# Rewriting the last attention unit of a transformer block: merged tiles into the denominators, four projections between the scores

## What was changed

For the unit before the last, GpSimd no longer adds the merged key tiles 1 and 3 to the sum in tile 4. TensorE instead multiplies each with the matrix of ones ("e"), ahead of "D", which then adds to what they left in the bank. ScalarE overwrites those two key tiles once "e" has read them, where it waited for GpSimd's addition. `LAST_ORDER` now puts the products of the first left tile behind the first three scores, and those of three more tiles between the scores, so that four left tiles instead of two are projected in the unit. The splitting of the first left tile by ScalarE and GpSimd moves into the unit before. The other engines' tails are put in an order to match: the moments of the first MLP chunk are taken inside the unit, apart from the normalised rows, and so three small tiles move to memory that is always kept; the block's transposes come two and one tiles earlier; a Gelu of one column is put right behind the square root; and in the first MLP chunk ScalarE takes a tile's Gelu before it splits the next weight piece, not after. One weight load of the tail is issued in the MLP loop instead.

```diff
@@ -60,8 +60,8 @@
     PROJ_LAG = PER_B + 1
 
 
-    LAST_ORDER = ("sssVVsJsJsJsJs" "sssVdVdsJsJsJsJs" "sssVdVdsJsJsJsJs" "sssVdVdDsJsJsJsJs"
-                  "JJJJJJJJVdVd")
+
+    LAST_ORDER = ("sss" + "J" * 12 + "sVVee" + "sJsJsJsJVdD" + "sJsJsJsJVd" * 6 + "J" * 8 + "Vd")
     LEFT = list(range(NU - 1 - PROJ_LAG, B * KT))
     HB = 2
     NPC = KM // HB
@@ -116,6 +116,10 @@
         cols = keep("cols", [P, 64])
         ln_scale = keep("ln_scale", [P, 2, KD, B])
         ln_shift = keep("ln_shift", [P, 2, KD, B])
+        stats2 = keep("stats2", [P, TT, 6])
+        moments2 = keep("moments2", [P, TT, 2])
+        inv_std2 = keep("inv_std2", [P, TT])
+        gelu_probe = keep("gelu_probe", [P, 1])
 
         s1 = Region()
         x_bufs = [s1(f"x_in{i}", [P, TT, D]) for i in range(2)]
@@ -218,9 +222,6 @@
         work = [s3(f"work{i}", [P, CH]) for i in range(2)]
         g_parts = [s3(f"g_parts{i}", [P, 2, CH], fp32r) for i in range(3)]
         rows3 = s3("rows3", [P, 4, D])
-        stats2 = s3("stats2", [P, TT, 6])
-        moments2 = s3("moments2", [P, TT, 2])
-        inv_std2 = s3("inv_std2", [P, TT])
         square_sum = s3("square_sum", [P, TT])
         wproj_region.close()
         project_region.close()
@@ -264,6 +265,7 @@
         dve_neghi = sem("dve_neghi")
         pe_st, act_exp, pe_pv, act_weighted = (sem("pe_st"), sem("act_exp"), sem("pe_pv"),
                                                sem("act_weighted"))
+        pe_merged = sem("pe_merged")
         pool_sum, pe_den, dve_turned, dve_recip, dve_spread, dve_attn = (
             sem("pool_sum"), sem("pe_den"), sem("dve_turned"), sem("dve_recip"),
             sem("dve_spread"), sem("dve_attn"))
@@ -328,9 +330,13 @@
         SUMS = ([int(w) for w, before in POOL_STEPS if w.isdigit() and not before]
                 + [int(w) for w, before in POOL_STEPS if w.isdigit() and before])
 
+
+        MERGED = [to for _, to in PAIRS.values()]
+        LAST_SUMS = [kt for kt in SUMS if kt not in MERGED]
+
         def sums_done(u, kt):
 
-            return len(SUMS) * u + SUMS.index(kt) + 1
+            return len(SUMS) * u + (LAST_SUMS if u == NU - 2 else SUMS).index(kt) + 1
 
 
 
@@ -1160,10 +1166,10 @@
                 pe.wait_ge(dve_gated, u - PROJ_LAG + 1)
             elif u:
                 pe.wait_ge(dve_attn, u)
-            pe.wait_ge(pool_sum, len(SUMS) * (u + 1))
+            pe.wait_ge(pool_sum, sums_done(u, (LAST_SUMS if u == NU - 2 else SUMS)[-1]))
             for h in range(GH):
                 i = pe.matmul(psum[h * HD:(h + 1) * HD, DEN_BANK, :], ones[:, :],
-                              probs(u, KT - ROTATING)[:, h, :], start=True, stop=True)
+                              probs(u, KT - ROTATING)[:, h, :], start=u < NU - 2, stop=True)
             i.then_inc(pe_den, 1)
 
         def pe_project_product(pe, n, bank, m):
@@ -1255,7 +1261,9 @@
                     act.wait_ge(pool_sum, sums_done(u - 1, before))
             else:
                 act.wait_ge(pe_pv, KT * (u - 1) + kt + 1)
-                if kt % 2:
+                if kt % 2 and u == NU - 1:
+                    act.wait_ge(pe_merged, MERGED.index(kt) + 1)
+                elif kt % 2:
                     act.wait_ge(pool_sum, sums_done(u - 1, kt))
                 else:
                     act.wait_ge(a_pair["AB"[kt // 2]], 16 * u)
@@ -1282,6 +1290,8 @@
                         act_weigh(act, u - 1)
                     elif what == "a" and tile >= 0:
                         act_project(act, tile)
+                        if u == NU - 2:
+                            act_project(act, LEFT[0])
 
 
 
@@ -1411,6 +1421,8 @@
                     elif what == "l":
                         if u - PROJ_LAG >= 0:
                             pool_project(pool, u - PROJ_LAG)
+                        if u == NU - 2:
+                            pool_project(pool, LEFT[0])
                     else:
                         pool_add(pool, v, int(what))
 
@@ -1493,20 +1505,32 @@
                 load_weights(sp, m)
 
         def sp_tail(sp):
-            for tile in range(LEFT[0] - 1, LEFT[2]):
+            for tile in range(LEFT[0] - 1, LEFT[4]):
                 store_gated(sp, tile)
 
             sp.wait_ge(pe_den, NU)
             sp.wait_ge(act_weighted, NU)
-            sp.wait_ge(pe_proj2, LEFT[2])
+            sp.wait_ge(pe_proj2, LEFT[4])
             load_rows3(sp, 0)
             loaded = 3
-            for n, tile in enumerate(LEFT[2:], 2):
+            for n, tile in enumerate(LEFT[4:], 4):
                 store_gated(sp, tile)
-                if n in (4, 5, 7, 8, 9):
+                if n in (4, 5, 7, 9):
                     load_weights(sp, loaded)
                     loaded += 1
             return TAIL_SPLITS, loaded
+
+        def pe_merged_denominators(pe, n):
+
+            u = NU - 2
+            if n == 0:
+
+                pe.wait_ge(dve_gated, LEFT[0])
+            pe.wait_ge(a_pair["AB"[n]], 16 * (u + 1))
+            for h in range(GH):
+                i = pe.matmul(psum[h * HD:(h + 1) * HD, DEN_BANK, :], ones[:, :],
+                              probs(u, MERGED[n])[:, h, :], start=n == 0, stop=False)
+            i.then_inc(pe_merged, 1)
 
         def pe_last_denominators(pe, kt):
             if kt == 0:
@@ -1520,7 +1544,7 @@
 
         def pe_tail(pe):
             u = NU - 1
-            scores, values, dens, products = 0, 0, 0, 0
+            scores, values, merged, dens, products = 0, 0, 0, 0, 0
             for what in LAST_ORDER:
                 if what == "s":
                     pe_score(pe, u, *divmod(scores, GH))
@@ -1531,56 +1555,63 @@
                     else:
                         pe_values(pe, u - 1, values - PV_LAG + KT)
                     values += 1
+                elif what == "e":
+                    pe_merged_denominators(pe, merged)
+                    merged += 1
                 elif what == "D":
                     pe_denominators(pe, u - 1)
                 elif what == "d":
                     pe_last_denominators(pe, dens)
                     dens += 1
                 elif what == "J":
-                    if products == 0:
-                        pe.wait_ge(dve_smax, ALL_MAXIMA)
                     n, m = divmod(products, 3 * KD)
+                    if m == 0:
+                        pe_wait_left_bank(pe, n)
                     pe_project_product(pe, LEFT[n], left_bank(LEFT[n]), m)
                     products += 1
-            for n, tile in enumerate(LEFT[2:], 2):
-                if n == 2:
-                    pe.wait_ge(dve_attn, NU - 1)
-                else:
-                    pe.wait_ge(dve_gated, tile - 2)
+            for n, tile in enumerate(LEFT[4:], 4):
+                pe_wait_left_bank(pe, n)
                 pe_project(pe, tile, left_bank(tile))
-                if n in (7, 8):
-                    pe_transpose_h(pe, 0, (2 * n - 14, 2 * n - 13))
+                if n in (5, 7):
+                    pe_transpose_h(pe, 0, (n - 5, n - 4))
+
+        def pe_wait_left_bank(pe, n):
+            if n < 2:
+                pe.wait_ge(dve_smax, ALL_MAXIMA)
+            elif n == 2:
+                pe.wait_ge(dve_attn, NU - 1)
+            else:
+                pe.wait_ge(dve_gated, LEFT[n - 3] + 1)
 
         def act_tail(act):
             u = NU - 1
-            act_project(act, LEFT[0])
             scores, values = 0, 0
             for what in LAST_ORDER:
                 if what == "s":
                     act_exponential(act, u, *divmod(scores, GH))
                     scores += 1
-                    if scores == 16:
-                        act_project(act, LEFT[1])
+                    if scores in (3, 14, 24, 32):
+                        act_project(act, LEFT[1 + (3, 14, 24, 32).index(scores)])
                 elif what == "V":
                     values += 1
                     if values == PV_LAG:
                         act_weigh(act, u - 1)
-            act_project(act, LEFT[2])
-            act_project(act, LEFT[3])
+            act_project(act, LEFT[5])
+            act_sqrt_mlp(act, 0)
+
+            act.wait_ge(act_sqrt2, 1)
+            act.activation(gelu_probe[:, :], inv_std2[:, 0:1], ACT.Gelu)
             act_weigh(act, u)
-            for n in (4, 5):
-                act_project(act, LEFT[n])
-            act_sqrt_mlp(act, 0)
 
             act.wait_ge(pe_den, NU)
             act.wait_ge(dve_gated, LEFT[2])
             act_weights(act, 0)
+            act_weights(act, 1)
             act_project(act, LEFT[6])
-            act_weights(act, 1)
+            act_weights(act, 2)
             act_project(act, LEFT[7])
-            act_weights(act, 2)
+            act_transpose_h(act, 0, (0, 1))
             act_project(act, LEFT[8])
-            act_transpose_h(act, 0, (0, 1))
             act_project(act, LEFT[9])
             act_transpose_h(act, 0, (2, 3))
             for m in range(3, TAIL_SPLITS):
@@ -1588,20 +1619,32 @@
```

(59 more changed lines are left out.)

## The computation

```python
tp = (silu(time_emb) @ Wt + bt)[:, None, :]
shift_msa, scale_msa, gate_msa, shift_mlp, scale_mlp, gate_mlp = jnp.split(tp, 6, axis=-1)
h = layernorm(x, g1, be1) * (1.0 + scale_msa) + shift_msa
qkv = (h @ Wqkv + bqkv).reshape(B, L, 3, H, HD)        # H = 16, HD = 32
q, k, v = jnp.moveaxis(qkv, 2, 0)
attn = softmax(einsum('blhd,bmhd->bhlm', q, k) * HD ** -0.5)
out = einsum('bhlm,bmhd->blhd', attn, v).reshape(B, L, D) @ Wproj + bproj
x = x + gate_msa * out
h = layernorm(x, g2, be2) * (1.0 + scale_mlp) + shift_mlp
x = x + gate_mlp * (gelu(h @ W1 + b1) @ W2 + b2)       # MLP = 2048
scale, shift = jnp.split(act_quant(cond) @ weight_quant(w_proj).T + b_proj, 2, axis=-1)
return rmsnorm(x, rms_weight) * (1.0 + scale) + shift
```

## Where the time went without the edit

| | |
|---|---|
| time, median of 3 | 3888.92 us (3887.3 to 3889.24) |
| time of the profiled execution | 3890.7 us |
| span of the profiled execution | 3887.8 us |
| TensorE busy | 3839.0 us, 99% of the span |
| VectorE, ScalarE, GpSimd busy | 62%, 46%, 52% |
| chain that ended last, by engine | TensorE 91%, GpSimd 5%, VectorE, DMA, ScalarE and issue 1% each |
| mean granted TensorE clock | 0.997 |

### Profiler output for the unedited kernel

One profiled execution on the slowest core, in us unless ns is written; L12 is line 12 of the kernel. 1 busy time (PEld: TensorE's weight loads), 2 busy tenths in 40 slices (PEclk: granted clock), 3 DMA queues, 4 the chain that ended last, 5 costly groups with the idle time before them and its releaser, 6 DMA issues.

```text
span 3887.8 us, 50174 instructions
## 1 busy us (share of the span) xinstructions
PE 3839.0 (99%) x18691; PEld 2645.9 (68%) x18691; DVE 2410.2 (62%) x4029; ACT 1807.3 (46%) x3228; POOL 2021.7 (52%) x685
## 2 busy tenths in 40 slices
PE   8999999999999999999999999999999999999998
PEld 6887875445555555555555555788888888888887
DVE  5566558888888888888888884244333334334443
ACT  3222224666666666666666665333333333333333
POOL 1000004899999999999999997422222223222221
PEclk9999999999999999999999999999999999999999
DMA  6544466667676766776667674211111211111110
GB/s 231 195 180 163 184 212 149 143 145 165 141 158 153 164 144 153 155 163 145 152 155 164 142 155 120 79 36 44 38 47 40 64 49 36 44 36 44 36 44 22
DMA packets 203663, 455.74 MB, mean 117 GB/s; under 512 B 16485, under 2 KB 55461, under 8 KB 187293
## 3 DMA queue, kind: packets, MB, share of 16 engines
q1 hardware_dynamic: 185276, 320.41, 28.8%
q0 software_dynamic: 18144, 132.13, 16.5%
HBM read 201.77 MB, written 117.54 MB: 82 GB/s over the span
## 4 chain that ended last, share of the span: by engine, by line
PE 91%; POOL 5%; DVE 1%; DMA 1%; issue 1%; ACT 1%; SPq 0%; POOLq 0%; ACTq 0%; DVEq 0%
PE psum L1138 13%; PE psum L1152 11%; PE psum L613 11%; PE psum L492 10%; PE psum L493 10%; PE psum L494 10%; PE psum L1757 6%; PE psum L1759 6%; PE psum L1761 6%; POOL probs_round L1390 4%; PE psum L1179 4%; PE psum L1165 1%; DMA qk_parts<-qk_out 1%; PE psum L1710 1%; PE psum L546 1%
## 5 line engine op out<-in xcount | busy, mean ns | idle before, releaser
L958 DVE TENSOR_REDUCE max_part<-psum 128x1 f32<-128x512 f32 x2048 | 1277.3, 681 | 215.2 <-PE psum L613 213.2
L1390 POOL TENSOR_TENSOR probs_round<-probs_round,probs_round 128x2048 f32<-128x2048 f32 x189 | 889.2, 4705 | 32.5 <-PE psum L1152 27.4
L1921 DVE TENSOR_TENSOR g_parts<-g_full,g_parts 128x512 fp32r<-128x512 f32 x256 | 265.9, 1039 | 822.2 <-ACT g_parts L1815 822.2
L1138 PE MATMUL psum<-q_stack,k_stack 98*128 98x512 f32 x2048 | 751.4, 417 | 9.4 <-ACT probs L1270 9.3
L613 PE MATMUL psum<-k_stack,q_stack 96*128 96x512 f32 x2048 | 753.7, 407 | 3.6 <-DVE max_part L958 1.4
L1270 ACT ACTIVATE probs_round<-psum 128x512 f32<-128x512 f32 x1024 | 554.2, 604 | 416.7 <-PE psum L1138 416.6
L1270 ACT ACTIVATE probs<-psum 128x512 f32<-128x512 f32 x1024 | 541.9, 601 | 149.9 <-POOL probs_round L1390 84.2
L1138 PEld LDWEIGHTS psum<-q_stack,k_stack 98*128 98x128 f32 x2048 | 376.7, 189 | 343.2 <-ACT probs L1270 147.2
L1390 POOL TENSOR_TENSOR probs_round<-probs_round,probs 128x2048 f32<-128x2048 f32 x126 | 578.0, 4587 | 9.8
L1811 ACT ACTIVATE g_full<-psum,cols 128x512 f32<-128x512 f32 x256 | 176.6, 690 | 820.1 <-PE psum L494 819.7
L2016 POOL TENSOR_TENSOR y_out<-y_out,rows 128x512 f32<-128x512 f32 x60 | 77.4, 1290 | 879.2 <-DVE y_out L1956 879.2
(11 more groups left out here) (183 smaller groups left out, 4989.0 us busy)
## 6 DMA issues: line engine op xcount, KB each, us to landing
probs<-probs POOLq DMA_DIRECT2D x126, 1024.0 KB, 7.9
qk_parts<-qk_out SPq DMA_DIRECT2D x128, 512.0 KB, 3.1
k_stack<-qk_parts SPq DMA_DIRECT2D x96, 512.0 KB, 6.9
q_stack<-qk_parts SPq DMA_DIRECT2D x192, 256.0 KB, 7.3
x_in<-in_x SPq DMA_DIRECT2D x16, 1024.0 KB, 5.4
v_rows<-v_out SPq DMA_DIRECT2D x64, 256.0 KB, 2.0
v_group<-v_rows SPq DMA_DIRECT2D x32, 512.0 KB, 11.7
gated_attention<-gated SPq DMA_DIRECT2D x64, 256.0 KB, 4.8
```

Source lines behind the costliest of these rows:

```text
L958: dve.reduce_max(max_part[:, n:n + 1], psum[:, SMAX[at.turn % 3], :], AX.X).then_inc(dve_smax, 1)
L1138: pe.matmul(psum[:, ST[n % 3], :], k_stack[G % 2][0:ROWS, h, kt * P:(kt + 1) * P], q_stack[u % 3][0:ROWS, h, :], start=True, stop=True).th ...
L1390: pool.tensor_tensor(total[:, :, :], total[:, :, :], probs(u, kt)[:, :, :], ALU.add).then_inc(pool_sum, 1)
```

## On the chip

The edit hardly moved the run time (-0.31%).

| | before | changed |
|---|---|---|
| time, median | 3888.92 us of 7 (3886.5 to 3889.54) | 3876.25 us of 7 (3874.08 to 3878.03) |
| ratio | | 0.9969, 95% interval 0.9957 to 0.9981 |
| profiled execution, time and span | 3890.7, 3887.8 us | 3876.25, 3874.5 us |
| TensorE busy | 3839.0 us | 3835.2 us |

The change saves 12.7 us, 0.31%. TensorE's waits from 2350 to 2450 us, the changed kernel: what waited for what, us in total, times, longest.

A forecast was written before the change was run, and what follows sets the result against it. The prediction took TensorE to bound the changed stretch, with only idle times and slow stretches to win back: 11.5 + 5.6 - 2.1 - 1.3 = 13.7 us, likeliest gain 14 us, so 3875 us, between 3870 and 3881.

The forecast's parts named there:

- 11.5 us of waits: TensorE's waits for a left tile's low part (1.48 us), exponentials (3.23), a gate (2.42) and the first Gelu (4.39) would go.
- 5.6 us of slow clock: Low granted clock behind the waits for exponentials and the first Gelu, about 3.0 and 2.6 us, would be won back.
- the two smallest waits: Smaller TensorE waits left out of the sum, taken to give back about what more changes between kinds of products cost.
- more changes between kinds of products: Inside the unit, these should cost about as much as the smaller waits, left out of the sum, give back.
- the two added denominator groups: Extra products on TensorE, at most 1.04 us each, 2.1 us of cost.
- a new wait for the transposes: Behind the last denominators and two left tiles, TensorE would wait about 1.3 us while VectorE normalises and writes rows.
- The prediction's step: Merged tiles wait for two products instead of two GpSimd additions, removing 3.23 us of wait and about 3.0 us of slow clock.
- the wait of 4.39 us: TensorE's wait for the first Gelu, which ScalarE takes after a DMA-fed weight piece; putting the Gelu ahead would remove it.
- The way to the other side: In the denser unit GpSimd makes left tiles' low parts too late, with new stops lowering the clock, ending at about 3888 us.

## Review

### Why the prediction was right, and which term was mis-sized

The prediction was 3875 us, between 3870 and 3881, 0.88 for faster; the kernel took 3876.25 us, 12.7 us less. The direction, the time and the causes of the gain were right. One term was too small by some 6 us, and a part of the measured difference arose outside the changed code, so that the close fit of the total is partly luck.

**The main cause.** The kernel became faster because TensorE, busy 99% of the span, no longer waits for other engines in the last attention unit and at the entry of the MLP. Before, it stood still there for 1.48 us (low part of a left tile), 3.23 us (exponentials that may not overwrite a merged tile), 2.42 us (a gate behind the normalised rows) and 4.39 us (the first Gelu), and for 0.59 and 0.35 us besides, 12.46 us in all; after, a single wait of 4.48 us is left. The stretch from the end of the unit before to the first product with W2 fell from 88.84 to 78.99 us.

**The prediction's sum, term by term.** It said 11.5 us of waits would go, and 5.6 us of slow clock behind two of them: both did, as the windows at 2370 and 2440 us show, which went from a granted clock of 0.66 and 0.74 to 1.00. (Another 0.2 us of slow clock, from 2439.55 to 2440 us, lay outside its windows.) It left out the two smallest waits, 0.94 us, against a cost of more changes between kinds of products, and no such cost shows. It put at most 2.1 us on the two added denominator groups: they took 1.83 us. It put 1.3 us on a new wait for the transposes (its own figures, 2.7 us to normalise the unit and 3.98 us for the rows less 5.5 us of products, give 1.2): this step was wrong in size. The wait was 4.48 us, and the clock behind it fell to 0.84 over the ten busy us from 2410 us, another 1.6 us, and to 0.50 over the 2.8 us from 2407.22 to 2410 us, 1.4 us more, 3.0 us together. The term was 7.5 us instead of 1.3. The measured terms make 12.46 + 5.6 + 0.2 - 1.83 - 4.48 - 3.0 = 8.95 us, and the stretch gave 9.85. Where the other 0.9 us comes from is not shown. It may be in the two runs of four scores that had nothing between them before and took 1.73 and 1.74 us, where a score between other products adds about 0.23 us; in the new order they are gone.

**Why the term was too small.** The prediction carried the 3.98 us that the four normalised rows took before over to their new place. In the new place GpSimd makes weight pieces and low parts beside them, and they took 6.98 us. With GpSimd held back until they were written they took 1.91 us, TensorE's wait for them vanished, and the kernel took 3873.58 us. So 3.98 us was no property of the operation either: it too was measured with GpSimd at work. The kernel before shows it: VectorE's four rows (shortest, median, longest in ns), GpSimd's first weight piece, and the windows of the first two rows and of the rest (length, then busy of TensorE, its weight loads, VectorE, ScalarE, GpSimd; granted clock, DMA share, GB/s):

```profile
L1889 DVE TENSOR_SCALAR xn<-x,moments,inv_std x4: 540/544/2610, 2410.0 to 2411.3; 128x512 f32<-128x512 f32 x4
```
```profile
2411.06 2.61 POOL L1455 TENSOR_TENSOR w_lo<-w_raw,w_hi 128x1024 fp32r<-128x1024 f32 x1 [1.60 <-ACT w_hi L1449]
```
```profile
2409.97:2411.00 1.03, 1.03 (x6) 0.87 (x5) 1.03 (x3) 1.03 (x2) 0.00 (x0) 1.00 0.00 0
2411.00:2413.95 2.95, 1.80 (x8) 1.15 (x7) 2.95 (x3) 2.42 (x4) 2.89 (x2) 1.00 0.00 0
```

Only the last row was slow, 2.61 us, and it began 0.3 us after GpSimd's weight piece; the DMA engines moved nothing meanwhile, so it was no DMA traffic that slowed it. The rest of the longer wait is a step that the prediction left out: VectorE stood idle for 0.67 us in the unit's normalisation until ScalarE had copied the weighted sums, and by the timeline ScalarE loads two tables (1.28 us each) just before that copy. No run put this order back alone.

**Why the total still fits.** The profiled execution of the kernel before was 3.9 us behind that of the changed kernel before the changed code began. That is chance of single executions for the larger part. In the seven kernels that were profiled, the 11,901st matmul, shortly before the changed code, starts at 2344.78 us in the kernel before and between 2340.84 and 2342.63 us in the other six, and two of these six run the order of the kernel before up to there: the one with only the Gelu order changed, 2.15 us ahead of it, has exactly its instructions, and the one with only the change's memory layout is 2.65 us ahead. The layout alone gave a ratio of 0.9996, interval 0.9986 to 1.0005: no gain is shown, though one of 3 to 4 us would still lie inside the interval. The profiled execution of the kernel before took 3890.7 us, 1.8 us over its median, which is about half of the 3.9. Where the slow clock falls also varies: with the same order in the last unit, the 2.42 us wait had no slow clock behind it in one execution and one in two others; in one of these two no wait was taken away, and the last unit with the passage to the MLP was 1.0 us longer. What the code saves is therefore 10 to 11 us by the traces (from the 11,901st matmul to the 6,001st from the last, 168.8 us against 178.8, or 179.8 with the layout alone) and 12.7 us by the medians, with 7.4 to 16.7 us by the interval of the ratio; the 2 us between the traces and the medians stay unresolved. They, and about 2 us of small gains that the prediction had not counted, made up for part of the term that was 6 us too small.

**The two largest parts.**

- Merged tiles as products on TensorE instead of additions on GpSimd: with that part alone undone the kernel took 3882.11 us, 5.9 us more than the changed kernel, and TensorE waited 3.60 us for exponentials again, with a granted clock of 0.82 to 0.84 around it. The prediction's step, 3.23 us and the slow clock for 1.83 us of products, holds.
- Gelu ahead of the weight piece: alone on the kernel before it gave 3881.22 us, 0.18% less. Taken out of the changed kernel it cost only 1.7 us (3877.99 us). The two parts don't add up, because the rewritten tail shortens the same wait in another way: ScalarE starts on the weight piece 5.2 us behind the first MLP product and not 6.3 us, and the Gelu's table, whose load took 1.28 us in the trace, is loaded ahead; together that is 2.4 of the 2.6 us by which the wait is shorter. The Trainium skill gives about 1283 ns for one load, in "ScalarE: Activation LUTs", What ACT_TABLE_LOAD costs; the trace agrees. The same place adds a drain of about 1380 ns for every switch, and the trace doesn't show it: in the kernel before the load starts 0.02 us after the weight piece ends, and the Gelu 0.01 us after the load. That the wait of 4.39 us was owed to the order of ScalarE's program alone was too simple: with the old order it was 1.79 us in the new tail, and the slow clock behind it did not come.

**The way to the other side.** The prediction's counter-case was that GpSimd would make the low parts of left tiles too late in the denser unit. It did not happen: no wait of TensorE for GpSimd is left in the stretch. The harm came through VectorE, which GpSimd slowed.

### What to carry to other kernels

When work is moved in time, the durations of the moved operations have to be read anew: look at what the other engines do at the new place, above all GpSimd beside VectorE operations that read SBUF, and take the shortest record of the operation as its own cost: three of the four rows took 0.54 us before the change already, and 3.98 us was the sum with the one that GpSimd slowed. Before adding up parts of a change, ask which of them remove the same wait: here the Gelu order alone was worth 7 us, the rest alone about 10, and both together 12.7. On a TensorE that hardly rests, a wait of over 3 us cost up to 1.9 times its length (3.23 us of wait and 3.0 us of slow clock), since the clock is low behind it; two groups of products more on TensorE, 1.83 us, were the cheap way to get rid of one.

### What the runs showed of the hardware

- VectorE's tensor_scalar of 128x512 fp32 from SBUF to SBUF took 0.48 us (1.91 us for four) with GpSimd idle and ScalarE busy, and up to 2.65 us beside GpSimd's tensor operations. A pair of subtractions with two SBUF inputs took 1.42 us with GpSimd idle and 4.70 us beside it. Two gates, which read PSUM and SBUF, took 1.27 us beside it, and one alone 0.69 us.
- TensorE's granted clock went to its lower level, 1.2 of 2.4 GHz, behind every wait of over 3 us that these traces have after the first 10 us (ten waits of 3.19 to 4.6 us, nine of them in the last unit or behind it), behind the one of 2.42 to 2.44 us in two of three executions, and behind none of 1.79, 2.35 or 2.63 us in the single executions that had them.
- Two profiled executions with the same instructions up to 2340 us (the kernel before and the one with the Gelu order alone) lay 2.47 us apart at 158 us already, 1.7 us of it by 59 us, with a stretch of slow clock between 45 and 50 us in one of them only.
